# Graph kernel: edges stored densely by source chunk, one send section of 17 tiles per chunk

## What was changed

The sort writes the edges of a source chunk one after the other into a dense table `edges` (no gap between blocks); a dense section is 17 tiles of 128 edges of one chunk, so any edge of a tile may belong to any of the chunk's 126 nodes. The send stage walks dense sections: its one-hot is 126 wide for each tile, it is transposed tile by tile, and the spread is one matmul per tile. The mid and last stages still read the slot table by blocks; SyncE fills that table during the send stage with one DRAM-to-DRAM copy of 128 rows per block, whose first row it reads from a small table `starts`, 21 of them per section. The table that is filled with empty records before the sort is `edges`, no longer `slots`; the records keep the node's number, and each stage subtracts the section's first node before it builds the one-hot.

```diff
+DT = 17
+DROWS = P * DT
+MAXD = NC + E // DROWS + 1
+SEND_GROUPS = ((0, 6), (6, 12), (12, DT))
+FILLS = 64
+EDGE_ROWS = -(-(MAXD * DROWS + (E // P + 2) * P) // (FILLS * P)) * (FILLS * P)
...
-            sp.dma_start(slots_dram[0:FIXED * SROWS, :].rearrange("(s p b) w -> p s (b w)", p=P, b=BPC),
+            sp.dma_start(edges_dram[:, :].rearrange("(s p b) w -> p s (b w)", p=P, b=EMPTY),
                          empty_s[:, :, :].rearrange("p b w -> p (b w)").unsqueeze(1)
-                         .to_broadcast([P, FIXED, BPC * SREC])).then_inc(tables_empty, 16)
+                         .to_broadcast([P, FILLS, EMPTY * SREC])).then_inc(tables_empty, 16)
...
-                            slots_dram[:, :], bass.IndirectOffsetOnAxis(ap=srow[h][:, t:t + 1], axis=0),
-                            rec[h][:, t, :], None, bounds_check=MAXSEC * SROWS - 1, oob_is_err=False)\
+                            edges_dram[:, :], bass.IndirectOffsetOnAxis(ap=srow[h][:, t:t + 1], axis=0),
+                            rec[h][:, t, :], None, bounds_check=MAXD * DROWS - 1, oob_is_err=False)\
...
+                    if k == 0:
+                        link(nc.vector.tensor_tensor(
+                            pg[k][:, :, :].rearrange("l t h -> l h t"), pref[k][:, :, bass.ds(g * GT, GT)],
+                            first[:, :].unsqueeze(2).to_broadcast([LO, HI, GT]), ALU.add))
+                    else:
+                        link(nc.vector.tensor_scalar(
+                            pg[k][:, :, :].rearrange("l t h -> l h t"), pref[k][:, :, bass.ds(g * GT, GT)],
+                            basecol[:, k:k + 1], None, ALU.add))
+                    link(nc.vector.tensor_scalar(pg_hi[k][:, :, :], pg[k][:, :, :], 512 * MAGIC, -512 * MAGIC,
...
+            sp.wait_ge(starts_in, 16)
+            padded = sp.value_load(k.sect_count[0:1, 0:1], min_val=NC, max_val=MAXSEC - 2)
+
+            def pad_blocks(s):
+                c = sp.value_load(k.walk[0:1, 0, bass.ds(s, 1)], min_val=0, max_val=NC)
+                layer = sp.value_load(k.walk[0:1, 1, bass.ds(s, 1)], min_val=0, max_val=(E // P + 1) * P)
+                _, firsts = nc.values_load_multi_w_load_instructions(
+                    starts[0:1, bass.ds(c * BPC, BPC)], engines=[sp.engine], min_val=0, max_val=MAXD * DROWS)
+                for b, first in enumerate(firsts):
+                    sp.dma_start(slots_dram[bass.ds(s * SROWS, SROWS), :].rearrange("(p b) w -> b p w", b=BPC)[b, :, :],
+                                 edges_dram[bass.ds(first + layer, P), :]).then_inc(copied, 16)
+
+            pad_blocks(0)
+            sp.wait_ge(copied, BPC * 16)
+            sp.dma_start(k.slot[:, :, :].rearrange("p b w -> p (b w)"),
+                         slots_dram[0:SROWS, :].rearrange("(p b) w -> p (b w)", b=BPC)).then_inc(first_in, 16)
             with sp.Fori(1, sections) as s:
                 sp.wait_ge(slot_used, s)
+                sp.nop(nofuse=True)
                 load_slots(s)
+                sp.wait_ge(copied, s * (BPC * 16))
+                sp.nop(nofuse=True)
+                pad_blocks(s)
+            with sp.Fori(sections, padded + 1) as s:
+                sp.wait_ge(copied, s * (BPC * 16))
+                sp.nop(nofuse=True)
+                pad_blocks(s)
+            sp.wait_ge(copied, padded * (BPC * 16) + BPC * 16)
+            sp.nop(nofuse=True)
...
             def send(s):
-                for g in range(NGR):
+                for g, (t0, t1) in enumerate(SEND_GROUPS):
                     pool.wait_ge(load_set, s * NGR + (g + 1))
                     pool.wait_ge(posd_set, s * NGR + (g + 1))
                     pool.nop(nofuse=True)
-                    for b in range(GB):
+                    for b in range(t1 - t0):
...
-                act.wait_ge(ohT_done, s + 1)
-                if not first:
-                    act.wait_ge(spread_done, s * NGR)
-                nc.scalar.copy(ohT[:, :], bank[0][0:CN, 0:P]).then_inc(ohT_set, 1)
-                for g in range(NGR):
+                for i in range(NT4):
+                    w = min(4, DT - 4 * i) * P
+                    act.wait_ge(ohT_done, s * NT4 + (i + 1))
+                    if not first:
+                        act.wait_ge(spread_done, s * NGR - NGR + groups_of(i))
+                    nc.scalar.copy(ohT[:, 4 * i * P:4 * i * P + w], bank[i % 2][0:CN, 0:w]).then_inc(ohT_set, 1)
+                for g, (t0, t1) in enumerate(SEND_GROUPS):
                     act.wait_ge(spread_done, s * NGR + (g + 1))
                     if not first:
-                        act.wait_ge(sent[g], s * (GB * 16))
+                        act.wait_ge(sent[g], s * ((t1 - t0) * 16))
                     nc.scalar.copy(load[g][:, :, 0:TROW],
-                                   bank[1 + g][:, 0:GB * TROW].rearrange("p (b f) -> p b f", b=GB)).then_inc(load_set, 1)
+                                   bank[2 + g][:, 0:(t1 - t0) * TROW].rearrange("p (b f) -> p b f", f=TROW))\
+                        .then_inc(load_set, 1)
                 act.wait_ge(t1_done, s + 1)
                 if not first:
                     act.wait_ge(out1_done, s)
-                nc.scalar.copy(t1[:, :], bank[4][0:K + 1, 0:CN]).then_inc(t1_set, 1)
+                nc.scalar.copy(basT[:, :], bank[5][0:K + 1, 0:CN]).then_inc(t1_set, 1)
...
-                pe.wait_ge(oh_set, s + 1)
-                nc.tensor.transpose(bank[0][0:CN, 0:P], oh[:, :, :].rearrange("p b j -> p (b j)"), k.ident[:, :])\
-                    .then_inc(ohT_done, 1)
-                pe.wait_ge(ohT_set, s + 1)
-                for g in range(NGR):
-                    pe.wait_ge(bd_set, s * NGR + (g + 1))
+                for i in range(NT4):
+                    pe.wait_ge(oh_set, s * NGR + groups_of(i))
+                    if i >= 2:
+                        pe.wait_ge(ohT_set, s * NT4 + (i - 1))
+                    elif not first:
+                        pe.wait_ge(ohT_set, s * NT4)
+                    for t in range(4 * i, min(4 * i + 4, DT)):
+                        last = nc.tensor.transpose(bank[i % 2][0:CN, (t - 4 * i) * P:(t - 4 * i + 1) * P], oh[:, t, :],
+                                                   k.ident[:, :])
+                    last.then_inc(ohT_done, 1)
+                pe.wait_ge(table_set, s + 1)
+                for g, (t0, t1) in enumerate(SEND_GROUPS):
+                    pe.wait_ge(ohT_set, s * NT4 + (t1 + 3) // 4)
                     if not first:
                         pe.wait_ge(load_set, s * NGR - (NGR - 1 - g))
-                    nc.tensor.matmul(bank[1 + g][:, 0:GB * TROW], ohT[:, :],
-                                     bd[:, g * GB:(g + 1) * GB, :].rearrange("n b f -> n (b f)"),
-                                     start=True, stop=True).then_inc(spread_done, 1)
+                    for t in range(t0, t1):
+                        last = nc.tensor.matmul(bank[2 + g][:, (t - t0) * TROW:(t - t0 + 1) * TROW],
+                                                ohT[:, t * P:(t + 1) * P], table[:, :], start=True, stop=True)
+                    last.then_inc(spread_done, 1)
                 if not first:
                     pe.wait_ge(t1_set, s)
-                for g in range(NGR):
+                for g, (t0, t1) in enumerate(SEND_GROUPS):
                     pe.wait_ge(bas_set, s * NGR + (g + 1))
-                    for b in range(g * GB, (g + 1) * GB):
-                        last = nc.tensor.matmul(bank[4][0:K + 1, b * NB:(b + 1) * NB], bas[g][:, b - g * GB, :],
-                                                oh[:, b, :], start=True, stop=True)
+                    for t in range(t0, t1):
+                        last = nc.tensor.matmul(bank[5][0:K + 1, 0:CN], bas[:, t, :], oh[:, t, :],
+                                                start=(t == 0), stop=(t == DT - 1))
                 last.then_inc(t1_done, 1)
                 pe.wait_ge(t1_set, s + 1)
                 if not first:
                     pe.wait_ge(acc_set, s)
-                nc.tensor.matmul(bank[5][0:CN, 0:HID + 1], t1[:, :], w1[:, :], start=True, stop=True)\
+                nc.tensor.matmul(bank[6][0:CN, 0:HID + 1], basT[:, :], w1[:, :], start=True, stop=True)\
...
-                link(nc.vector.tensor_tensor(oh[:, :, :], k.iota_j[:, :].unsqueeze(1).to_broadcast([P, BPC, NB]),
-                                             slot[:, :, 0:1].to_broadcast([P, BPC, NB]), ALU.is_equal))
-                dve.sem_inc(oh_set, 1)
-                for g in range(NGR):
+                link(nc.vector.tensor_tensor(node[:, :], slot[:, :, 0:1].rearrange("p b o -> p (b o)"),
+                                             k.secbase[1][:, bass.ds(s, 1)].to_broadcast([P, DT]), ALU.subtract))
+                for t0, t1 in SEND_GROUPS:
+                    nc.vector.tensor_tensor(
+                        oh[:, t0:t1, :], k.iota_bj[:, :].unsqueeze(1).to_broadcast([P, t1 - t0, CN]),
```

(181 more changed lines are left out.)

105 lines of the change are left out of this document (58 added, 47 removed).

## The computation

```python
# layer 0 (feat: 4 heads x 32)
e = leaky_relu(el[src] + er[dst], 0.2)
alpha = softmax of e over the edges of one dst
agg = segment_sum(feat[src] * alpha, dst)            # then a GRU-like update, elu
# layer 1 (K = 125 spline kernels, basis from pseudo[E, 3])
h = elu(spline_conv(ones, row=src, col=dst, basis, stn1_w, stn1_b))   # 64 wide
h = elu(spline_conv(h, src, dst, basis, stn2_w, stn2_b))
t = elu(h @ stn3_w + stn3_b) @ stn4_w + stn4_b
new_pseudo = clip(pseudo + t[dst] - t[src], 0, 1)
out = x + spline_conv(x, src, dst, basis(new_pseudo), conv_w, conv_b)
```

## Where the time went without the edit

| | us |
|---|---|
| median of 3 runs (lowest to highest) | 3129.04 (3128.2 to 3130.44) |
| the profiled execution's own time | 3130.76 |
| its span in the profile | 3128.8 |
| busy: GpSimd (POOL) | 1992.7 |
| busy: TensorE matmul (PE) | 1872.7 |
| busy: VectorE (DVE) | 1752.5 |
| busy: ScalarE (ACT) | 535.4 |

### Its profile

One profiled execution on the slowest core, in us unless ns is written; L12 is line 12 of the kernel. 1 busy time (PEld: TensorE's weight loads), 2 busy tenths in 40 slices (PEclk: granted clock), 3 DMA queues, 4 the chain that ended last, 5 costly groups with the idle time before them and its releaser, 6 DMA issues. The chain is left out here.

```text
span 3128.8 us, 44495 instructions
## 1 busy us (share of the span) xinstructions
PE 1872.7 (60%) x12429; PEld 1422.4 (45%) x12429; DVE 1752.5 (56%) x5731; ACT 535.4 (17%) x1466; POOL 1992.7 (64%) x2002
## 2 busy tenths in 40 slices
PE   6210000424444444429999999999984566666666
PEld 5210000323444443325566567777753455455555
DVE  6987666433333333346666765666456666666664
ACT  1000000100000000012223223322211222222221
POOL 0277777767777777767665655666201777777774
PEclk9999999999999999999999999999955778777787
DMA  4622222010000000012121111112100111111111
GB/s 145 208 78 78 79 88 68 4 36 15 15 15 15 15 14 14 15 45 47 44 55 43 45 42 43 43 43 55 31 8 9 17 18 18 18 17 17 18 18 15
DMA packets 111352, 125.74 MB, mean 40 GB/s; under 512 B 56587, under 2 KB 86586, under 8 KB 111163
## 3 DMA queue, kind: packets, MB, share of 16 engines
q1 hardware_dynamic: 47796, 87.51, 9.1%
q0 software_dynamic: 62944, 36.28, 7.8%
q10 hardware_dynamic: 548, 1.29, 0.1%
HBM read 99.76 MB, written 27.73 MB: 41 GB/s over the span
## 5 line engine op out<-in xcount | busy, mean ns | idle before, releaser
L1242 POOL DMA_INDIRECT mid_rows<-h1rows,next_index x525 | 530.3, 1010 | 319.1 <-issue 165.8
L1896 POOL DMA_INDIRECT last_rows<-node,next_index x525 | 518.8, 988 | 295.4 <-issue 291.7
L899 POOL DMA_INDIRECT drows<-load,posd x525 | 527.7, 1005 | 168.3 <-issue 159.5
L443 POOL DMA_INDIRECT slots<-rec,srow x392 | 399.3, 1019 | 255.3 <-issue 255.3
L1317 PE MATMUL mid_bank<-mid_sums,w 125*64 125x126 f32 x3200 | 456.8, 470 | 7.4 <-ACT mid_sums L1280 7.4
L1958 PE MATMUL last_bank<-last_mixed,last_bas 128*125 128x192 f32 x1050 | 296.2, 458 | 243.4 <-DVEq L2038 243.4
L959 PE MATMUL send_bank<-oh,bas 128*126 128x6 f32 x1050 | 227.3, 356 | 314.8 <-DVE bas L1035 314.8
L1958 PEld LDWEIGHTS last_bank<-last_mixed,last_bas 128*125 128x125 f32 x1050 | 263.4, 275 | 274.4 <-issue 245.9
L1306 PE MATMUL mid_bank<-mid_mixed,mid_bas 128*125 128x384 f32 x1050 | 353.1, 492 | 53.3 <-DVEq L1411 53.3
L1317 PEld LDWEIGHTS mid_bank<-mid_sums,w 125*64 125x64 f32 x3200 | 320.5, 164 | 137.3 <-ACT mid_sums L1280 15.4
L959 PEld LDWEIGHTS send_bank<-oh,bas 128*126 128x126 f32 x1050 | 225.8, 336 | 332.4 <-issue 331.1
(11 more groups left out here) (303 smaller groups left out, 2265.7 us busy)
## 6 DMA issues: line engine op xcount, KB each, us to landing
blkrow<-key_rows SPq DMA_DIRECT2D x28, 896.0 KB, 8.0
drow<-drows SPq DMA_DIRECT2D x26, 798.0 KB
lorow<-key_rows SPq DMA_DIRECT2D x28, 525.0 KB, 9.7
drows<-empty_d SPq DMA_DIRECT2D x1, 10773.0 KB, 55.9
drows<-load,posd POOLq DMA_INDIRECT x525, 2.2
mid_rows<-h1rows,next_index POOLq DMA_INDIRECT x525, 2.6
last_rows<-node,next_index POOLq DMA_INDIRECT x525, 2.5
slots<-rec,srow POOLq DMA_INDIRECT x392
```

The source lines that it names most:

```text
L443: nc.gpsimd.indirect_dma_start(slots_dram[:, :], bass.IndirectOffsetOnAxis(ap=srow[h][:, t:t + 1], axis=0), rec[h][:, t, :], None, bounds_ ...
L899: nc.gpsimd.indirect_dma_start(drows_dram[:, :], bass.IndirectOffsetOnAxis(ap=posd[g][:, b:b + 1], axis=0), load[g][:, b, :], None, bounds ...
L1242: nc.gpsimd.indirect_dma_start(rows[g][:, b, :], None, h1_dram[:, :], bass.IndirectOffsetOnAxis(ap=t.index[g][:, b:b + 1], axis=0)).then_i ...
L1896: nc.gpsimd.indirect_dma_start(rows[g][:, b, :], None, node3_dram[:, :], bass.IndirectOffsetOnAxis(ap=t.index[g][:, b:b + 1], axis=0)).the ...
```

## Forecast, written ahead of the run

GpSimd's indirect DMAs were taken to pace the send stage, with SyncE and TensorE hidden. From 3129 us, 130 us saved and 25 us given back made 3024 us, range 2995 to 3085.

## Timing with the edit

Change in run time: +2.8%.

The kernel became slower: 3215.19 us (3213.43 to 3218.72, 4 runs) against 3129.74 us before, a ratio of 1.0275, 95% interval 1.0257 to 1.0293. The profiled execution took 3213.79 us and its span is 3212.0 us.

A forecast was written before the change was run, and what follows sets the result against it.

The forecast's parts named there:

- 17 tiles for 21, still 25 sections, 425 indirect DMAs for 525: Send stage: 2000 edges per average chunk fit a dense section of 2176, so 100 indirect DMAs fewer.
- 130 us less on GpSimd: Send stage: 100 indirect DMAs fewer at 1.304 us each, if GpSimd keeps setting the pace at 22.2 us a section.
- TensorE fits into the section, if closely: Send stage: basis product, spreads and transposes of 17 tiles take about 20 to 22 us, within GpSimd's 22.2 us.
- SyncE issues copies 0.54 us apart, 11.4 us for 21, 15 us with the register loads, hidden behind the sends: Send stage: SyncE's 21 copies and register loads per section, estimated at 15 us, cost no kernel time.
- Given back, 25 us: Whole kernel: losses from fill, VectorE bookkeeping, send ramp, left-over copies and an extra mid and last operation, 25 us added.
- fill, bookkeeping and ramp: Before and early in sends: 5.0 MB fill largely ahead of first scatter, VectorE bookkeeping 7 us, longer first-section ramp 10 us.
- the copies that are left over at the end: End of the send stage: slot-table copies still unfinished after the sends, 5 us.
- The strongest way to end slower: Send stage: copies do not overlap, about 1.5 us each on SyncE, section 31 us, 3230 us total; any slower outcome 0.11.

## Afterwards

### Why the prediction was wrong

The kernel was forecast at 3024 us, faster, and took 3215.19 us.

The main cause of the measured outcome is that SyncE became the pacing engine of the send stage. For each section it loads 21 first rows into registers, bounds them and issues 21 copies, and this took 30.1 us, where 17 sends on GpSimd take about 22 us and the 21 sends before took 27.4 us. With the register loads left out and all copies kept (from other rows of the edge table), the kernel took 3011.25 us; with the copies left out and the loads kept, the last send started at 1248 us of the span, as it did without the loads, and not at 1430 us. Neither half alone is too long, the sum is.

Step by step:

- *17 tiles for 21, still 25 sections, 425 indirect DMAs for 525*: held; 425 are in the trace, at 0.97 us in the median.
- *130 us less on GpSimd*: available, but not had. With SyncE's loads out of the way the sends lasted 568 us from the first start to the last, against 687 us before, 119 us less, and the whole kernel came 117 us under the old one (3011.25 against 3128.31 us).
- *TensorE fits into the section, if closely*: held, with more room than forecast. Without SyncE's loads the section was 22.0 us with TensorE at a granted clock of 0.72, and TensorE was busy for 13.5 us of it, where 20 to 22 us had been added up. The lower clock of the changed kernel (0.63 in the send stage) did not make it slow: with only the load of the section's slots moved to ScalarE's queue the clock was 0.66 while the sends ran, and they ended 172 us earlier.
- *SyncE issues copies 0.54 us apart, 11.4 us for 21, 15 us with the register loads, hidden behind the sends*: this is the step that failed. The 0.54 us had been read off a loop of the sort whose transfers have addresses that need little arithmetic (0.33 to 0.36 us of issue and 0.04 us of arithmetic each); these copies cost 0.84 us each (0.52 us of issue, the rest moves and address arithmetic), so 17.6 us for 21 and not 11.4 us. And 3.6 us had been guessed for the loads, without a row, where 9.5 to 12.4 us went by from the slot load to the first copy: 1.4 or 4.3 us for the load of the 21 registers, 5.2 us of arithmetic and assertions on them, the rest for two smaller loads, a short wait for the copies before and the slot load itself. Instead of 15 us it was 30.1 us, and the load of the next section's slots stood behind all of it on the queue.
- *Given back, 25 us*: the later start of the send stage was 8.4 us where fill, bookkeeping and ramp had been put at 17 us; the copies that are left over at the end cost 18 us (29 us from the end of the last send to the mid stage, 11 before) where 5 us were forecast; mid and last took no longer, where 3 us had been allowed.
- *The strongest way to end slower*, copies at 1.5 us each with their loads, a section of 31 us and 3230 us in all, is close to what happened: 30.1 us over 21 is 1.43 us. It was SyncE's instructions that took the time and not the landing of the copies, for which SyncE waited 8.8 us in 23 waits over the stage. Any slower outcome had been given a chance of 0.11, while the forecast went by the 15 us.

The other suspicions were tried. With the load of the section's slots issued by ScalarE the last send started at 1257 us of the span, but the copies went on until 1449 us and the kernel took 3208.98 us: the order on the queue is not it, the amount is. With the table of first rows laid out so that every load was short, 2.85 us less in 19 of 26 sections, the kernel took 3160.17 us, 55 us less: here each microsecond on SyncE's stream is one on the kernel's end.

### What to carry to other kernels

An engine that only issues transfers has a throughput too: count its instructions per round (register loads, bounds, address arithmetic, issues) and compare their sum with the round of the engine that paces the stage, taking each price from a row of the same form. Handing data-dependent addressing to an idle queue was hidden here only while that sum stayed below the round: 21 copies without register loads, 16.3 us, fitted under 22 us, and with 9.5 to 12.4 us of register work and slot load ahead of 17.6 us of copies they did not. If a load of the next round stands behind such a block in the same queue, every microsecond over goes straight into the round. Moving that load to another queue freed the sends and not the kernel (3208.98 us), as the next stage needs all the copies.

### What the runs showed of the hardware

- Loading 21 consecutive words into SyncE's registers took 1.43 us when the load began at a multiple of 16 bytes in the table (chunks 0, 4, 8, ... with 84 bytes a chunk; all chunks with 96 bytes), and about 4.27 us otherwise: 68 or 203 ns a register. The Trainium skill, page "Runtime: NRT & Kernel Launch", section "Instruction fetch mechanics", puts a TENSOR_LOAD at about 200 ns per register even in bulk. The loads here, from a table in SBUF, agree with it at the other addresses, and the aligned ones took a third of it.
- A gather of 128 rows landed 12.8 us (mid) and 16.0 us (last) after its issue when all its indices were 0, against 2.5 and 2.4 us with the indices of real edges. That run changed more than the indices, but the same gathers of the same tables are issued on both sides; that the repeated row is the reason was not tested by itself.
- Loading the registers was not all of their cost: each of the 21 values passed through arithmetic of 0.15 us and an assertion of 0.02 us, 5.2 us a section. That the bounds given with the load ask for these is read from the program; no run left them out.
